# Score chunks behind the twelve products of a slot instead of in front of them

### Which function is being tuned?

```python
def ref(x, ctx, mlp_weight, mlp_bias, gate_w, expert_w):
    w_enc, w_dec = mlp_weight[0][:512], mlp_weight[0][512:]
    h = layernorm(x)
    x = x + (h @ w_dec)[:, :, None] + (ctx @ w_enc)[:, None, :] + mlp_bias[0]
    h = layernorm(x)                                   # then on (rows, 512)
    chosen = argmax(einsum("bsh,eh->bse", h, gate_w))  # one expert of 8 for each token
    return x + h + (h @ expert_w[chosen].T)            # chosen expert's product
```

### Which lines change?

Within TensorE's program for a slot, the loops that call `score` and `score_ctx` are moved from in front of `score_enc`, the two small weight steps and `multiply` to the end of the slot. The order of every other engine's program stays.

```diff
                 s = step_at(u, 4)
                 if s is not None:
                     transpose_enc(s)
-                for s in range(max(0, (u - SCORE) // TS - 1), min(NS, u // TS + 1)):
-                    for c in range(HC):
-                        if scored_at(s, c) == u:
-                            score(s, c)
-                for c in range(HC):
-                    s = step_at(u, c)
-                    if s is not None:
-                        score_ctx(s, c)
                 s = step_at(u, SCORE)
                 if s is not None:
                     score_enc(s)
@@
                     spread_bounds(b)
                 if tile_on(n):
                     multiply(n, e)
+                for s in range(max(0, (u - SCORE) // TS - 1), min(NS, u // TS + 1)):
+                    for c in range(HC):
+                        if scored_at(s, c) == u:
+                            score(s, c)
+                for c in range(HC):
+                    s = step_at(u, c)
+                    if s is not None:
+                        score_ctx(s, c)
```

### What does the profiler show before the change?

One profiled execution on the slowest core, in us unless ns is written; L12 is line 12 of the kernel. 1 busy time (PEld: TensorE's weight loads), 2 busy tenths in 40 slices (PEclk: granted clock), 3 DMA queues, 4 the chain that ended last, 5 costly groups with the idle time before them and its releaser, 6 DMA issues.

```text
span 659.0 us, 14444 instructions
## 1 busy us (share of the span) xinstructions
PE 558.9 (85%) x3809; PEld 292.2 (44%) x3870; DVE 473.0 (72%) x1438; ACT 341.9 (52%) x671; POOL 421.1 (64%) x404
## 2 busy tenths in 40 slices
PE   4421536699999999999999999999999989999994
PEld 2210212355555555554555454545454545555551
DVE  4250599578787878787878787877777968787761
ACT  1030867356464646464655555555555656666640
POOL 4431635576767676767677777776767777757421
PEclk9655656799999999999999999999999999999997
DMA  8999885669696969696969696967645455434110
GB/s 303 354 334 335 323 318 141 185 186 303 205 321 194 304 215 303 201 317 201 321 164 338 209 305 199 318 195 257 166 163 148 128 136 169 150 125 130 62 80 13
DMA packets 59114, 145.29 MB, mean 220 GB/s; under 512 B 32796, under 2 KB 33180, under 8 KB 49824
## 3 DMA queue, kind: packets, MB, share of 16 engines
q0 software_dynamic: 25776, 67.54, 32.7%
q10 hardware_dynamic: 8064, 58.72, 26.0%
q1 hardware_dynamic: 25200, 18.11, 9.5%
HBM read 112.42 MB, written 35.83 MB: 225 GB/s over the span
## 4 chain that ended last, share of the span: by engine, by line
PE 59%; DVE 14%; DMA 10%; issue 8%; POOL 6%; ACT 2%; SPq 1%; POOLq 0%; ACTq 0%; DVEq 0%
PE ps_mm L710 40%; PE ps_lnT L689 6%; PE ps_x L618 4%; POOL queue L422 4%; PE ps_e L588 4%; DMA c_in<-in_ctxT 3%; DMA queue<-payload,entry 3%; DVE loT L1054 2%; DVE xb L1048 2%; DMA x_in<-in_xT 2%; PE ps_bcast L681 1%; PE ps_rows L672 1%; DMA meta<-queue 1%; DMA xb<-in_x,meta 1%; DVE oh L1039 1%
## 5 line engine op out<-in xcount | busy, mean ns | idle before, releaser
L710 PE MATMUL ps_mm<-w_all,hiT 128*128 x1080 | 323.8, 382 | 1.1
L710 PE MATMUL ps_mm<-w_all,loT 128*128 x540 | 205.4, 380 | 0.0
L536 ACT ACTIVATE hiT<-ps_lnT 128x512 f16<-128x512 f32 x135 | 80.6, 597 | 222.5 <-PE ps_lnT L689 222.1
L422 POOL DMA_INDIRECT queue<-payload,entry x128 | 132.4, 1035 | 92.4 <-DVE payload L942 58.0
L432 POOL DMA_INDIRECT xb<-in_x,meta x136 | 144.0, 1059 | 72.9 <-issue 36.1
L438 POOL DMA_INDIRECT out<-res,meta x135 | 137.6, 1019 | 64.1 <-issue 34.2
L1062 DVE SCALAR_TENSOR_TENSOR res<-ps_mm,pick_scale,xb 128x512 f32<-128x512 f32 x135 | 101.2, 750 | 100.7 <-PE ps_mm L710 100.1
L710 PEld LDWEIGHTS ps_mm<-w_all,hiT 128*128 128x128 f16 x1080 | 99.9, 98 | 126.4 <-issue 25.8
L528 ACT ACTIVATE ln<-xb,ln_bias,rstd 128x512 f32<-128x512 f32 x135 | 108.3, 802 | 0.0
L1048 DVE SCALAR_TENSOR_TENSOR xb<-xb,delta,ps_bcast 128x512 f32<-128x512 f32 x136 | 100.4, 738 | 8.9 <-PE ps_bcast L681 8.6
L506 ACT ACTIVATE junk<-xb,meta 128x512 bf16<-128x512 f32 x136 | 96.9, 713 | 11.8 <-DMA xb<-in_x,meta 11.8
(11 more groups left out here) (113 smaller groups left out, 443.0 us busy)
## 6 DMA issues: line engine op xcount, KB each, us to landing
c_in<-in_ctxT ACTq DMA_DIRECT2D x28, 1024.0 KB
x_in<-in_xT ACTq DMA_DIRECT2D x28, 1024.0 KB, 8.9
w_all<-in_w_T SPq DMA_DIRECT2D x8, 1024.0 KB, 18.3
c_in<-in_ctxT SPq DMA_DIRECT2D x4, 1024.0 KB
x_in<-in_xT SPq DMA_DIRECT2D x4, 1024.0 KB, 15.6
meta<-queue SPq DMA_DIRECT2D x136, 3.0 KB
xb<-in_x,meta POOLq DMA_INDIRECT x136, 8.0
out<-res,meta POOLq DMA_INDIRECT x135
```

The lines of the kernel that those rows point to most:

```text
L422: pool.indirect_dma_start(queue, bass.IndirectOffsetOnAxis(ap=entry[:, j:j + 1], axis=0), payload[:, s * TS + j, :], None, bounds_check=en ...
L536: nc.scalar.activation(hiT[:, n % 2, :], ps_lnT[:, :], ACT.Copy).then_inc(hi_set, 1)
L710: last = nc.tensor.matmul(ps_mm[:, n % 2, :], lhs[:, n % 2, xs], w[:, bass.ds(e, 1), here].rearrange("p a h -> p (a h)"), start=(k == 0), ...
```

### What were the times without the change?

| What | Value |
| --- | --- |
| Time, median of 3 runs | 657.02 us (656.28 to 658.21) |
| Profiled execution, its own time / span | 660.89 us / 659.0 us |
| TensorE (PE) matmul busy, whole span | 558.9 us (85%) |
| VectorE (DVE) busy | 473.0 us (72%) |
| ScalarE (ACT) busy | 341.9 us (52%) |
| GpSimd (POOL) busy | 421.1 us (64%) |
| PE busy, 0 to 100 us | 36.1 us |
| PE busy, 170 to 300 us | 126.16 us of 130 |
| PE busy, 300 to 430 us | 125.69 us of 130 |
| PE busy, 560 to 659 us | 88.35 us of 99 |
| Granted TensorE clock, 170 to 560 us | 1.00 |

### Faster or slower?

Change in run time: +0.82%.

| | Before | After |
| --- | --- | --- |
| Time, median | 657.47 us (656.28 to 658.21, 4 runs) | 662.64 us (661.43 to 663.76, 4 runs) |
| Ratio | | 1.0082, 95% interval 1.0066 to 1.0098 |
| Profiled execution, its own time / span | 660.89 / 659.0 us | 661.43 / 659.5 us |
| PE matmul busy | 558.9 us | 571.8 us |
| Idle of PE in front of the oh transposes, 170 to 560 us | 6.3 us | 5.8 us |

The change costs about 5.2 us. The two profiled executions differ by only 0.5 us as a whole, because the one of before lost some microseconds in the filling phase (slot 45 began at 159.42 us, against 155.31 us after). The whole spans therefore say nothing here. The slots do, and a slot is the time from the start of one `transpose_ln` group to the next.

The account below looks back on a forecast made before the run. TensorE was taken to bound the kernel where tiles are multiplied and chunks scored. From 657.0 us, plus 5.1 for late copies, minus 1.1 for the oh wait and zero for seams, it predicted 661 us, range 655.5 to 665.

Parts of the forecast that it names:

- late copies: Behind a step's last chunks: se and sx copies start late and hold their transposes 0.18 and 0.26 us, 5.1 us in all.
- shorter wait: TensorE's wait for oh, the one-hot matrix it transposes: 0.1 us less per step, 11 steps, -1.1 us.
- seams: TensorE's weight loads before and behind a chunk, not prefetched: as many as before, so zero, up to 0.05 us each way.
- TensorE bounds: Slots 36 to 129: TensorE busy 126.16 of 130 us, no matmul removed, so only waits and seams between groups count.
- VectorE's head start: Slot behind a scoring slot: finish, taking up a tile's products, can start about 0.6 us earlier as multiplied is signalled sooner.
- The strongest way to a faster kernel: Finish's head start removes the 6.3 us oh wait and copies hide: 651 us; faster by over 0.3% given 0.14.

### Why the forecast's number held and its reasons did not

The forecast was 661.0 us, 4.0 us slower; measured were 662.64 us, 5.2 us slower. That the number was near is luck. It was added up from 5.1 us for late copies, -1.1 us for a shorter wait and nothing for seams. By the slots it was nothing for the copies, about -0.5 us for the wait, and about 5.8 us for seams. Two terms were wrong and nearly made up for each other.

The main cause is the seams on TensorE, the places where narrow matmuls (128*32 weights: the score chunks and the small `score_enc`) and full-width ones (128*128) meet. The work goes in periods of eight slots, a slot being one tile on TensorE, and the engine had next to no idle time in the tile phase, so each hundredth at a border between groups of matmuls came out in the time. Eight slots rose from 33.06 to 33.50 us, and 0.44 us x 12 = 5.3 us is all of the loss. Of the 0.44, about 0.27 is in the six slots whose fp32 transposes now stand right behind a narrow score chunk (0.66 instead of 0.60 us for the group). The other 0.17 is in the slot in which a short narrow group, score_enc, had stood next to the x chunk. Parted by the products, each has a border on both sides: 3.76 us from the oh transposes to the end of the slot, against 3.54, of which 0.05 us less waiting for oh gave back a part. With one bf16 matmul (the broadcast) put in front of the transposes, those six slots fell back exactly to their lengths of before. With score_enc and its x chunk also joined again in front of the products, the time was 0.9995 (0.9977 to 1.0013) of the kernel before, though five of the six scoring slots still had their chunks behind the products. And with every chunk behind them, score_enc joined, the bf16 matmul first and the register load early, it was 1.0008 (0.9988 to 1.0028). Chunks behind the products are thus free in themselves; their neighbours cost. One gap stays: in four of the eight kernels made to test this, the medians stood 1.3 to 2.7 us further over the kernel before than the slots account for, most so (2.7 us) where score_enc was put behind its x chunk and nothing else was added. In three of the four, about 1.6 us may be the slot near the end that the last section tells of.

Point by point:

- *TensorE bounds, and only waits and seams can change the time*: right.
- *The late copies of the scores hold their transposes by 0.18 and 0.26 us per step, 5.1 us in all*: wrong, the measured hold is zero. For sx the forecast overlooked that the slot of the last x chunk also holds a ctx chunk: the copy started at 310.40, 0.30 us ahead of the next slot's transposes at 310.70. For se the copy did end late (319.87) and the weight loads of its transposes did begin later: 0.58 us behind the slot's start (319.93) where it was 0.44, of which 0.06 us came from the longer group in front. But the matmuls came at their usual distance from the broadcast, 0.21 us: full-width matmuls have their loads done some 0.2 us ahead, and that lead took the delay. With the last chunks of each step back in front, the se copy ended 0.8 us early and the kernel was still 1.0090 (1.0065 to 1.0115) of the one before.
- *VectorE's head start takes 0.1 us off each wait for oh, 1.1 us in all*: the mechanism was right and the size half. The wait fell from 6.3 to 5.8 us. In the slot before VectorE's long run, VectorE took up the products (its finish) 0.46 us ahead of the next slot's transposes (318.89 and 319.35) instead of 0.20 behind, but its next step (the mix) still waited for TensorE's broadcast, idle 0.62 us. The strongest way to a faster kernel, the whole 6.3 us, thus stayed closed.
- *As many seams as before, so zero, with up to 0.05 us each way*: this is the failed step that held the whole loss. The count was wrong for one slot of eight, where a narrow pair was split, and the seams aren't alike: one that leads into fp32 transposes costs about 0.05 us more than one into the fp16 products. The forecast named 0.05 us but didn't multiply it by six slots and twelve steps, which makes 3.6 us. Measured were 0.27 us per eight slots, 3.2 us in all, for these, and 0.22 us, 2.6 us in all, for the split pair.

These rows of the kernel after the change show the mix, fp32 transposes behind full-width products (322.66 and 322.87), and the two unlike seams, of which the first leads into a chunk and the second into the fp32 transposes:

```profile
320.26 0.75 DVE L1048 SCALAR_TENSOR_TENSOR xb<-xb,delta,ps_bcast 128x512 f32<-128x512 f32 x1 [0.62 <-PE ps_bcast L681]
...
322.66 0.57 PEld L689 LDWEIGHTS ps_lnT<-cst,ln 128*128 128x128 f32 x4
...
322.87 0.60 PE L689 MATMUL ps_lnT<-cst,ln 128*128 128x128 f32 x4
...
330.66 0.16 PEld L618 LDWEIGHTS ps_x<-x_in,gates 128*32 128x32 f32 x8 [0.42 <-issue]
330.66 0.64 PE L618 MATMUL ps_x<-x_in,gates 128*32 128x256 f32 x8
...
331.23 0.42 PEld L689 LDWEIGHTS ps_lnT<-cst,ln 128*128 128x128 f32 x4 [0.41 <-issue]
331.23 0.66 PE L689 MATMUL ps_lnT<-cst,ln 128*128 128x128 f32 x4
```

A weight load that starts together with its own matmul, as at both seams here, was not done ahead. In a row of full-width groups the loader starts 0.21 us before. The fp32 load is the longer one to expose, 141 ns on average for the transposes (L689) and 98 for the fp16 products (L710). That this difference is the 0.05 us fits the numbers and was not tested apart from the move of the bf16 matmul. The Trainium skill, page "TensorE: Matmul & The Clock Gate", section on weight-path perf modes, says that the fast weight load is on when the number of weights is 128 and the type is not FP32. The trace's 98 ns for fp16 and 141 ns for fp32 agree with that in direction.

### What carries over to other kernels?

On a saturated TensorE, the order of groups is a cost of its own. Count the borders between narrow and full-width matmuls, keep short narrow groups together, and let the group behind such a border be one with a short weight load (here bf16 or fp16, not fp32 transposes). Add up small costs over the slots and periods in which they return before calling them nothing. Compare a periodic kernel by the length of its period, slot by slot: here 0.05 us in a slot could be read where whole runs scatter by 2 us.

### What did the runs show of the hardware that was not expected?

- An x chunk of eight narrow matmuls took 0.45 us from its start to the next group's when that was narrow too, and 0.57 when it was full-width; twelve products took 2.61 and 2.69 us in front of a full-width and a narrow group. A pair of borders, there and back, costs 0.20 to 0.25 us: with the ctx chunks alone behind the products, slot 0 scored on both sides of them and rose from 4.57 to 4.80 us.
- The Trainium skill's page "TensorE: Matmul & The Clock Gate", in its part on packing small matmuls, says that a weight load is pulled ahead of matmuls under way when it targets a row group that doesn't conflict, or the background weight buffer; its list behind that says that a load overlaps only when the row group differs. The traces differ from the second wording: loads of full-width groups ran 0.21 us ahead over the same rows (322.66 and 322.87). The first wording leaves room for that. At the borders between narrow and full-width groups, load and matmul started together. The measurement decides.
- The register load of the next tile's expert, at the head of a slot, was hidden behind the products and behind a chunk: from an x chunk to the full-width group behind it 0.57 us passed with that load between them and without. It stood open by about 0.3 us when the small score_enc and one chunk were all that lay between the products and the next slot. In the kernel with these two behind the products and the bf16 broadcast in front of the transposes, doing the load ahead of them took the slot from 5.12 to 4.95 us. What exactly held the sequencer was not measured apart.
- Slot 137 stands behind the last long wait for a gather, in which TensorE was idle for 1.1 to 4.0 us. It took 3.29 to 3.30 us in six of the ten profiled executions, those of before and of the changed kernel among them, and 4.77 to 4.99 in the other four. In those four the granted clock fell: with score_enc behind the x chunk and the broadcast first, it was 0.61 over 540 to 544 us (0.50, the lower of its two levels, up to 543), behind 3.96 us of idle time, and in the changed kernel it was 1.00 behind 2.85 us. Length alone doesn't decide: with the last chunks back in front it fell behind 3.03 us, and in the kernel before it stayed at 1.00 behind 3.04. It makes 1.5 to 1.7 us of an execution, and has no part in the difference between the profiles of before and after.

```profile
540.00:544.00 4.00, 3.95 (x16) 1.82 (x16) 2.24 (x4) 1.08 (x3) 3.18 (x3) 0.61 0.56 185
```

```profile
540.00:544.00 4.00, 4.00 (x25) 2.25 (x24) 3.65 (x6) 2.76 (x7) 3.26 (x3) 1.00 0.69 218
```

These are rows of the windows view (stretch, its length, busy us and instructions of PE, PEld, DVE, ACT and POOL, granted clock, DMA share, GB/s), the kernel with score_enc behind the x chunk and the broadcast first above, the changed kernel below.
